# A graph kernel's message sums: four groups for one add at a loaded node offset, where there were two

**Profile.** The page is one execution under the profiler, slowest core; times in us unless marked ns, Lnnn a source line. Parts: engine busy times, 40 slices in busy tenths (PEclk is TensorE's granted clock), DMA queues, the critical chain, the costliest instruction groups (busy, mean ns, idle before and its releaser), DMA issues. The chain is left out here.

```text
span 2306.6 us, 62931 instructions
## 1 busy us (share of the span) xinstructions
PE 1943.5 (84%) x17426; PEld 1479.5 (64%) x17426; DVE 1451.0 (63%) x7084; ACT 1041.7 (45%) x2435; POOL 1535.3 (67%) x1587
## 2 busy tenths in 40 slices
PE   4599888998988887898988988889888989875787
PEld 3277666666666665676666666666666667654776
DVE  5577666666666666666666666667666666753322
ACT  4065554554544554554554454445554445540000
POOL 2677777777777777777777777777777777740000
PEclk8799999989999999989989899999999989987888
DMA  6344444444444444444444444444444444427866
GB/s 188 98 144 136 129 123 125 128 133 120 128 132 117 132 128 124 130 115 132 129 132 120 121 133 122 133 119 132 129 116 132 129 124 129 132 89 309 347 246 261
DMA packets 238831, 331.29 MB, mean 144 GB/s; under 512 B 157187, under 2 KB 170752, under 8 KB 238393
## 3 DMA queue, kind: packets, MB, share of 16 engines
q1 hardware_dynamic: 186178, 222.13, 30.9%
q0 software_dynamic: 51008, 105.73, 17.1%
q10 hardware_dynamic: 1332, 0.48, 0.1%
HBM read 280.02 MB, written 48.15 MB: 142 GB/s over the span
## 5 line engine op out<-in xcount | busy, mean ns | idle before, releaser
L392 POOL DMA_INDIRECT work<-y_table,src_rows x1563 | 1518.3, 971 | 528.1 <-issue 467.9
L562 DVE TENSOR_SCALAR cell_hot<-cell_key,cell_of 128x392 bf16<-128x392 f16 x2352 | 646.3, 329 | 61.0 <-issue 37.5
L877 PE MATMUL bank<-work,wu_cat 128*128 128x512 f32 (+1 forms) x782 | 474.7, 691 | 213.9 <-DMA work<-y_table,src_rows 213.3
L758 ACT ACTIVATE cells<-cell_banks 128x784 fp8e4<-128x784 f32 x392 | 322.7, 823 | 616.8 <-PE cell_banks L886 603.4
L869 PEld LDWEIGHTS bank<-wm_bot,work 128*128 128x128 f32 x3126 | 461.0, 212 | 212.4 <-issue 212.4
L886 PE MATMUL cell_banks<-cell_hot,low_hot 128*128 128x392 bf16 x2352 | 490.2, 346 | 36.7 <-DVE low_hot L565 36.0
L565 DVE TENSOR_SCALAR low_hot<-iota_b,keys 128x128 bf16<-128x128 bf16 x2352 | 488.5, 278 | 0.0
L869 PE MATMUL bank<-wm_bot,work 128*128 128x128 f32 x3126 | 460.8, 296 | 0.0
L899 PEld LDWEIGHTS bank<-hot,msgs 128*128 128x128 f32 x3126 | 406.8, 194 | 37.6 <-DVE aggT L576 8.7
L744 ACT ACTIVATE msgs<-bank 128x512 f32<-128x512 f32 x391 | 233.3, 597 | 409.1 <-PE bank L877 400.6
L899 PE MATMUL bank<-hot,msgs 128*128 128x48 f32 x3126 | 393.8, 269 | 1.6 <-DVE aggT L576 1.4
(11 more groups left out here) (150 smaller groups left out, 1363.2 us busy)
## 6 DMA issues: line engine op xcount, KB each, us to landing
work<-in_edges_T SPq DMA_DIRECT2D x196, 512.0 KB
adjacency<-cells SPq DMA_DIRECT2D x49, 784.0 KB
work<-y_table,src_rows POOLq DMA_INDIRECT x1563
work<-adjacency SPq DMA_DIRECT2D x7, 3136.0 KB, 12.7
aggT<-adjacency SPq DMA_DIRECT2D x7, 3136.0 KB, 12.0
hT<-adjacency SPq DMA_DIRECT2D x5, 3136.0 KB, 13.5
keys<-fields SPq DMA_DIRECT2D x784, 4.5 KB
y_table<-work SPq DMA_DIRECT2D x7, 448.0 KB, 6.2
```

The lines of the kernel that those rows point to most:

```text
L392: pool.indirect_dma_start(gathered[n][:, t, :], None, y_table[:, :], bass.IndirectOffsetOnAxis(ap=src_rows[:, q, n * GT + t:n * GT + t + 1 ...
L562: dve.tensor_scalar(cell_hot[:, w % HB, t, :], cell_key[:, :], cell_of[:, q, w, t:t + 1], None, ALU.is_equal)
L758: act.activation(cells[:, q, :, 2 * p:2 * p + 2, :].rearrange("p a w d -> p w a d"), pair.rearrange("p w (a d) -> p w a d", d=SUB), ACT.Co ...
L877: pe.matmul(pm[n % 2][:, 0:c * D], ident, gathered[n][:, 0:c, :].rearrange("p t f -> p (t f)"), start=False, stop=True).then_inc(joined, 1)
```

**Starting point.**

| what | value |
|---|---|
| median of three runs | 2310.44 us (2307.88 to 2313.64) |
| the profiled execution | 2308.15 us, span 2306.6 us |
| mean granted TensorE clock | 0.913 of full speed |
| TensorE matmul busy | 1943.5 us, 84% |
| GpSimd busy | 1535.3 us, 67% |
| VectorE busy | 1451.0 us, 63% |
| ScalarE busy | 1041.7 us, 45% |
| GpSimd busy from 1400 to 1800 us, inside the loop | 304.29 us of 400 us |

**Reference program.**

```python
msg = relu(concatenate([x[src], edge_attr], axis=-1) @ W_msg + b_msg)      # layer 1, one row per edge
summed = segment_sum(msg, dst, num_segments=n)
mean_msg = summed / maximum(counts, 1.0)[:, None]
h = concatenate([x, mean_msg], axis=-1) @ W_upd + b_upd                    # then layer norm, relu(h + x)
...
norm = dinv[src] * dinv[dst]                                               # layer 2, two such convolutions
out = segment_sum((h @ W)[src] * norm[:, None], dst, num_segments=n) + b
```

**Change tried.** Two constants change. `SG` 2 to 4 makes four groups (16 tiles) share one PSUM sum; there are then two adds and two first-node offsets per iteration in place of four, and an edge load brings 2048 columns (1 MB) in place of 1024 (512 KB), issued when the four groups that it overwrites have been multiplied. `SPAN` 48 to 80 is the width in nodes of the one-hot that VectorE makes, of the `scatter` product's moving operand, and of the add.

```diff
 GT = 4
-SG = 2
-SPAN = 48
+SG = 4
+SPAN = 80
```

**Predicted.** GpSimd's gathers were taken to bound the loop at 1986 us; VectorE's and TensorE's extra work fit into slack, so the terms summed to about 0, giving 2309 us, no measurable change, range 2297 to 2325 us.

**After the run.** The kernel now needs 0.6% more time.

The changed kernel takes 2323.44 us (median of four runs, 2321.90 to 2325.29) against 2309.16 us for the kernel before (four runs): a ratio of 1.006, 95% interval 1.0042 to 1.0078. It is 14 us slower. The profiled execution took 2324.22 us, span 2322.6 us.

What follows compares the result with a forecast made beforehand.

Steps and rivals of the forecast that it cites:

- the sum on the path: Whole loop: net effect of all terms, about 0, perhaps 1 or 2 us off where a gather did wait.
- gathers set the pace of the loop: GpSimd in the loop: 1563 gathers of 971 ns plus 467.9 us of issue, 1986 us, nearly the whole loop.
- The change touches no gather: GpSimd's gathers in the loop: the change leaves them alone, so no time was added or saved there.
- VectorE's extra work fits into its idle time: VectorE, behind TensorE: between a small gain and a loss of about 20 us, on an engine with idle time.
- the bound of 89 us: VectorE's message one-hots, 192 to 320 elements: at most 568 ns each, up to 391 x 227 ns more.
- The saving set against them: VectorE's adds: 98 of 196 dropped, each 203 ns with about 585 ns idle before it, 77 us.
- The TensorE products: TensorE's 3126 scatter products, 48 to 80 columns: 11 ns more each, 34 us; at most 27 ns, 84 us.
- some 220 us of waiting: TensorE's waiting for gathers in the whole loop, taken as slack that absorbs the wider products.
- The stated way to slower: Larger edge pieces hold up gather descriptors or TensorE's first products: 15 ns per gather, 23 us, 2333 us; slower 0.16.

**Why the prediction was wrong.**

The main cause of the outcome: the message one-hot on VectorE grew from 192 to 320 elements a partition, from 341 to 473 ns, and gathers on GpSimd that start beside it last longer; the gathers set the loop's pace, and their busy time rose from 1518.3 to 1536.1 us. With only the width changed, groups and edge pieces as before, the kernel was slower by 0.51%; with the whole change but only 48 of the 80 columns compared, which leaves the other columns at zero, it was 0.28% faster than before. By the number of columns compared, all else as in the changed kernel, the time relative to the kernel before was as follows (one-hot and gather from one trace each, the ratio from the medians):

| columns compared | one-hot, ns | mean gather, ns | ratio to the kernel before |
|---|---|---|---|
| 4 | 167 | 956 | 0.9878 |
| 48 | 341 | 972 | 0.9972 |
| 80 (the change) | 473 | 983 | 1.006 |
| 100 | 556 | 986 | 1.0125 |

That 2323 us still lies within the range given, 2297 to 2325 us, is luck: the sum on the path was about 0 and had no term for what happened. Point by point:

- That gathers set the pace of the loop, 1518 us busy and 468 us of issue, was right. The last gather starts 15.7 us later after the change (2069.2 against 2053.5 us), and the span ends 16.0 us later.
- "The change touches no gather" is the step that failed. It holds for the program text, and not for the trace: the gathers' number and issue time stayed, but each lasted 11.4 ns longer on the mean, 1563 x 11.4 ns = 17.8 us on the path. The prediction set that term at zero.
- That VectorE's extra work fits into its idle time was right as a statement on VectorE and wrong as a price. The one-hots added 51.5 us of busy time (133.5 to 185.0 us), within the bound of 89 us given, and VectorE still waited for TensorE. The saving set against them, 77 us for 98 adds, was misread: most of it was idle time before the adds, and the adds' busy time fell only from 39.7 to 22.5 us. But the price of an operation there is also what it does to a gather beside it, and idle time doesn't absorb that. The trace of before had the sign of it: a gather's median was 944 ns, its mean 971, and the 45 gathers with a one-hot running 0.1 us after their start were longer by 234 ns on the mean.
- The TensorE products were thought to cost up to 84 us against some 220 us of waiting. They cost almost nothing: 269 ns at 48 columns, 270 at 80. TensorE as a whole was busy for less time, 1904.0 us against 1943.5, at a mean granted clock of 0.934 against 0.913.
- The fewer adds did save VectorE's time, but no time of the kernel: with 80 columns and edge pieces of 512 KB, the ratio was 1.0051 with four adds per iteration and 1.0052 with two. The run with 48 columns compared was some 6 us faster than the kernel before (2311.71 against 2317.63 us), though its gathers, in a trace of its fastest run, were no shorter; where these 6 us come from is open, and nothing shows them as the price of the rest of the change.
- The stated way to slower, 15 ns on each gather, had nearly the right size and the wrong source, the larger edge pieces. With pieces of 512 KB put back, the kernel stayed 0.52% slower than before and the gathers at 984 ns.

What in a gather is held is only partly settled. In each of the 45 gathers before and the 74 after that had the one-hot running 0.1 us after their start, the gather was longer than 944 ns, by at least 69 and 108 ns. Where a `cell_hot` operation (one of the other one-hots that VectorE makes) followed the message one-hot, the gather was longer by the time from its own start to the one-hot's end, less 88 ns, to within 4 ns, in all 8 gathers before and all 12 after. That fits a gather that stands still from about its first 0.1 us to the end of the VectorE operation. Where a `u_sb` operation of the node update followed at once, the gather was released about at the one-hot's end in all 9 cases before, and only about at the end of the `u_sb` operation in all 34 after; these 34 hold 17.3 of the 28.6 us. Why the following operation holds the gather only after the longer one-hot is open.

The Trainium skill, page "SBUF — State Buffer", section "Who interferes with whom", says that VectorE and GpSimd share a port pair, and that an instruction of VectorE with two SBUF inputs contends with a GpSimd instruction that reads SBUF. The trace agrees for this one-hot: the gathers that had it running 0.1 us after their start were longer by 0.0, 10.5, 28.6 and 34.6 us in sum where it has 16, 192 (the kernel before), 320 and 400 elements. The same section lists `tensor_scalar` among the operations that can take the pair too, when their operands meet the conditions of a mode that uses both ports. That agrees with the run in which four one-input operations replaced the one-hot: 51 of the 220 gathers with one of them running at that moment were longer by 50 ns or more, and the mean gather stayed at 987 ns. Which of the two engines took the port, and when, is in no record here; that the one-hot's length lengthens the gathers is shown, and that it does so through the port is not.

**What to carry to other kernels.**

When GpSimd's DMA instructions set the pace, count VectorE's operations as work beside them, not as work in VectorE's slack: compare the mean duration of the gathers with their median, and look at what VectorE runs where they are long. An operation of one engine can lengthen another's without any wait in the profile, so a sum over waits and semaphores leaves it out. Before widening an operation to save others, try its length alone: here 4, 48, 80 and 100 columns told the cause from everything else in the change.

**What the runs showed of the hardware that was not expected.**

- An indirect DMA of 128 rows of 512 bytes takes 944 ns on GpSimd, in the median of the traces before and after, but 1.12 us where a one-hot of 192 elements began 0.08 us before it, and 1.25 us where it was one of 320. With a `u_sb` operation before and behind the one-hot, single gathers took 1.35 and 1.80 us. With the one-hot cut to 16 elements the mean was 956 ns.
- A one-hot made by four one-input operations costs VectorE 314.1 us in sum against 185.0 us, holds 51 of the 220 gathers that have one of them running 0.1 us after their start, and leaves the mean gather at 987 ns.
- An fp32 product with a moving operand of 80 columns took TensorE 270 ns and one of 48 columns 269 ns.
